# Loading an output projection's weights over the attention mask, and moving the wait for the attention's last store

**Profiler page.** The page is one execution under the profiler, slowest core; times in us unless marked ns, Lnnn a source line. Parts: engine busy times, 40 slices in busy tenths (PEclk is TensorE's granted clock), DMA queues, the critical chain, the costliest instruction groups (busy, mean ns, idle before and its releaser), DMA issues.

```text
span 2151.9 us, 36267 instructions
## 1 busy us (share of the span) xinstructions
PE 1962.8 (91%) x12064; PEld 1252.5 (58%) x12064; DVE 1464.3 (68%) x3928; ACT 1261.5 (59%) x3013; POOL 756.2 (35%) x632
## 2 busy tenths in 40 slices
PE   7978999999897669999999999988999999999999
PEld 4522333333234446777676676676777777767767
DVE  7778888888863557568568567556757756756855
ACT  4526666666664337647547646645754764764663
POOL 1033221121322466056146236335505604613620
PEclk9969999999999879999999999999999999999999
DMA  6667434535315620000000000023001000000000
GB/s 179 166 116 150 67 46 63 68 50 98 59 71 145 183 84 1 21 20 1 21 15 6 19 13 11 1 81 113 2 20 40 1 21 20 21 20 20 21 2 30
DMA packets 105447, 112.29 MB, mean 52 GB/s; under 512 B 49800, under 2 KB 84272, under 8 KB 104240
## 3 DMA queue, kind: packets, MB, share of 16 engines
q1 hardware_dynamic: 104688, 101.06, 20.7%
q0 software_dynamic: 576, 8.91, 1.1%
HBM read 67.21 MB, written 42.47 MB: 51 GB/s over the span
## 4 chain that ended last, share of the span: by engine, by line
PE 46%; ACT 6%; DVE 6%; issue 4%; POOL 3%; DVEq 0%; ACTq 0%; POOLq 0%
PE qkv_ps L1370 11%; PE s_ps L1416 5%; PE pt_ps L1487 5%; PE s_ps L1474 4%; PE o_ps L1512 3%; PE qkv_ps L1432 3%; POOL inv_norm L1841 2%; PE pt_ps L1474 2%; PE o_ps L1474 2%; ACT x_all L1686 2%; PE s_ps L1432 2%; PE pt_ps L1560 2%; PE o_ps L1560 2%; PE turn_ps L1396 2%; PE turn_ps L1496 1%
## 5 line engine op out<-in xcount | busy, mean ns | idle before, releaser
L690 ACT ACTIVATE probs<-st_ps 128x512 f32<-128x512 f32 (+3 forms) x768 | 330.0, 494 | 165.8 <-PE st_ps L595 165.3
L1370 PE MATMUL qkv_ps<-w_qkv,x_parts 128*128 128x512 f32 x1152 | 315.2, 419 | 32.8 <-DVE x_all L1933 19.6
L580 PE MATMUL s_ps<-k_stack,q_stack 96*128 96x512 bf16 (+3 forms) x768 | 242.5, 347 | 36.5 <-DVE piece_negmax L735 25.6
L1370 PEld LDWEIGHTS qkv_ps<-w_qkv,x_parts 128*128 128x128 f32 x1152 | 217.3, 197 | 85.6 <-issue 33.9
L735 DVE CUSTOM_DVE_ANT_0 att_in<-s_ps,causal 128x128 f32<-128x128 f32 (+3 forms) x512 | 233.6, 484 | 42.3 <-PE s_ps L580 42.1
L1956 DVE CUSTOM_DVE_ANT_0 x_all<-s_ps,band 128x256 f32<-128x256 f32 (+1 forms) x512 | 178.5, 402 | 113.6 <-PE s_ps L1416 112.8
L1686 ACT ACTIVATE x_all<-x_all,negmax 128x256 f32<-128x256 f32 (+1 forms) x512 | 249.4, 491 | 5.8 <-DVE negmax L1956 5.4
L595 PE MATMUL st_ps<-q_stack,k_stack 98*128 98x512 bf16 (+3 forms) x768 | 241.4, 335 | 12.3 <-ACT probs L690 10.1
L1708 ACT COPY att_in<-pt_ps 128x512 f32<-128x512 f32 (+1 forms) x256 | 143.2, 559 | 154.6 <-PE pt_ps L1487 153.3
L817 POOL TENSOR_SCALAR_AFFINE_SELECT probs<-probs 128x512 f32<-128x512 f32 x128 | 81.2, 634 | 415.0 <-ACT probs L690 415.0
L1849 POOL TENSOR_TENSOR x_all<-x_all,turn_by 128x512 f32<-128x512 f32 x128 | 179.9, 1425 | 99.0 <-PE turn_ps L1396 57.0
(11 more groups left out here) (150 smaller groups left out, 3396.6 us busy)
## 6 DMA issues: line engine op xcount, KB each, us to landing
qk_scratch<-parts SPq DMA_DIRECT2D x64, 192.0 KB, 2.8
q_stack<-qk_scratch SPq DMA_DIRECT2D x96, 128.0 KB, 6.7
k_stack<-qk_scratch SPq DMA_DIRECT2D x96, 128.0 KB, 7.2
w_ffn<-ffn_weights POOLq DMA_DIRECT2D x4, 2176.0 KB, 11.5
x_in<-xt_scratch SPq DMA_DIRECT2D x16, 512.0 KB, 4.1
ffn_weights<-w_high SPq DMA_DIRECT2D x2, 2176.0 KB, 7.6
ffn_weights<-w_raw SPq DMA_DIRECT2D x2, 2176.0 KB, 13.2
att_scratch<-att SPq DMA_DIRECT2D x32, 128.0 KB, 2.0
```

The costliest lines, as they stand in the source:

```text
L580: pe.matmul(s_ps[i % 3][:, 0:kw], q_stack[0:STK, slot, h, qt * P:(qt + 1) * P], k_stack[0:STK, slot, h, k0:k0 + kw], start=True, stop=True ...
L690: act.activation(probs[:, n % 3, h, q0:CH], st_ps[i % 3][:, q0:CH], ACT.Exp).then_inc(exp_done.sem, 1)
L1370: mm = pe.matmul(qkv_ps[:, part * CH:(part + 1) * CH], x_parts[:, w % XR, xp, k, :], w_qkv[:, wp, k, part * INNER:(part + 1) * INNER], sta ...
```

**Timings so far.**

| | us |
|---|---|
| median of 3 runs (lowest to highest) | 2152.83 (2150.84 to 2154.77) |
| profiled execution, its own time | 2153.61 |
| its span, first to last instruction | 2151.9 |
| TensorE (PE) busy | 1962.8 (91%) |
| VectorE (DVE) busy | 1464.3 (68%) |
| ScalarE (ACT) busy | 1261.5 (59%) |
| GpSimd (POOL) busy | 756.2 (35%) |
| mean granted TensorE clock | 0.967 |

**Reference program.**

```python
# first part: x = x + attn(layernorm(x))
q, k, v = proj(wq, bq), proj(wk, bk), proj(wv, bv)        # (b, 16, t, 16)
scores = jnp.einsum('bhqd,bhkd->bhqk', q, k) * scale
mask = jnp.triu(jnp.full((t, t), NEG, jnp.float32), k=1)
attn = jax.nn.softmax(scores + mask, axis=-1)
out = jnp.einsum('bhqk,bhkd->bhqd', attn, v)
out = out.transpose(0, 2, 1, 3).reshape(b, t, d)
x = x + (out @ wo + bo)
# second part: x = x + f(layernorm(x)); f is two layers, each
#   x = x + local_attention(qkv(shift(x))) @ wo2
#   x = x + (a * gelu(g)) @ w2 + b2,  a, g = split(layernorm(shift(x)) @ w1 + b1)
...
```

**Modification.**

`w_o` has no buffer of its own any more: it is a view of `causal`, which has the same size. It is loaded in `causal_attention`, after the last use of the mask, ahead of the eight loads of attention tiles. The semaphores for it and for the attention's stores are made once in `build` and handed to both functions. The wait for the stores at the end of the first block goes, and the load that first reads the fourth batch's output (tile 24) waits for them instead. TensorE waits for `w_o` at its first product, not ahead of its first transpose.

```diff
@@ causal_attention
-        att_stored = [sem(f"att_stored{c}") for c in range(NC)]
+        att_stored = out_in[4]
...
             def load_first_outputs():
-                att_tiles, att_in = out_in
+                att_tiles, att_in, w_o, w_o_in = out_in[0:4]
                 sp.wait_ge(piece_done.sem, when(piece_done, (B - 1, SLOTS - 1), NP * HG, NP * HG - 1))
+                sp.dma_start(w_o, a["wo"].rearrange("(k p) n -> p k n", p=P)).then_inc(w_o_in, 16)
                 for c in range(NC):
                     sp.wait_ge(att_stored[c], 16 * (NG + 1))
...
             load_first_outputs()
             store(B * NG - 1, 1)
             sp.wait_ge(w_stored, 32 * DEPTH)
-            for c in range(NC):
-                sp.wait_ge(att_stored[c], 16 * (B * NG + 1))
@@ project_causal
-        w_o = sb("w_o", [P, KD, D])
-        att, att_in = out_in
+        att, att_in, w_o, weights_in, att_stored = out_in
...
-        weights_in = sem("w_o_in")
...
-            sp.dma_start(w_o[:, :, :], a["wo"].rearrange("(k p) n -> p k n", p=P)).then_inc(weights_in, 16)
...
             def load(i):
                 b, t = i // NT, i % NT
+                if i == (B - 1) * NT:
+                    for s in att_stored:
+                        sp.wait_ge(s, 16 * (B * NG + 1))
                 sp.wait_ge(at_ready.sem, at_ready.of(b, t - AR))
...
-            pe.wait_ge(weights_in, 16)
...
             def project(b, t):
+                if b == 0 and t == 0:
+                    pe.wait_ge(weights_in, 16)
                 pe.wait_ge(att_t_ready.sem, att_t_ready.of(b, t))
@@ build
         out_in = [ctx.enter_context(nc.sbuf_tensor("att_in", [P, AR, NG, GF], F32)),
                   [ctx.enter_context(nc.semaphore(f"att_in{i}")) for i in range(AR)]]
+        out_in.append(causal[:, :].rearrange("p (k n) -> p k n", k=KD))
+        out_in.append(ctx.enter_context(nc.semaphore("w_o_in")))
+        out_in.append([ctx.enter_context(nc.semaphore(f"att_stored{c}")) for c in range(NC)])
```

**Predicted.** The prediction took the store's wait and the weights' load, in series at the seam, to set the pause; removing both gave 2152.83 - 4.4 = 2148.4 us, with a little for the clock 2148.3, range 2145.0 to 2151.3 eight times in ten.

**Effect.** The edit hardly moved the run time (-0.16%).

| | before | after |
|---|---|---|
| median, us (18 runs each) | 2153.02 (2148.47 to 2155.99) | 2149.24 (2145.89 to 2151.77) |
| profiled execution, its own time | 2153.61 | 2149.65 |
| its span | 2151.9 | 2147.9 |
| mean granted clock | 0.967 | 0.967 |

The ratio is 0.9984, with a 95% interval of 0.9978 to 0.9991: faster by 1.9 to 4.7 us. The medians differ by 3.8 us.

A forecast was written before the change was run, and what follows sets the result against it.

The forecast's parts named there:

- Two waits in series, both removed: Seam between causal attention and output projection: 1.6 us for the last store to land, 2.76 us from weights' issue to use.
- The crossing between the blocks: From attention's block to the projection's: about 0.5 us stays after the store's issue (0.36 us), so TensorE starts at 668.8.
- likelier branch: Whole kernel: faster by over 0.2%, below 2148.5 us, chance 0.52; within 0.2% had 0.42.
- The early transfers end in time: Before the seam: weights ahead of eight tile loads delay their end about 1.2 us, to about 665.5, still ahead of it.
- The moved wait costs nothing: Store wait moved to the load of tile 24, some tens of us later, where it should cost nothing.
- The clock at the seam neither gives nor takes: After the seam: same half-clock stretch expected, until 3.8 us after TensorE's new start, so nothing gained or lost.
- extra "up to 1 us" from a shorter pause: Clock at the seam: a shorter pause could win up to 1 us.
- Everything behind shifts: Behind the seam: everything depends on it and shifts by the same amount, 4.3 to 4.4 us; projection keeps its pace.
- The way to the slower side: Longer or one more half-clock stretch: 10 us costs about 5 us, met twice about 2158 us; slower by over 0.2%: 0.06.

**Why the prediction came out as it did.**

**The cause.** The kernel became faster by 3.8 us in the median (2153.02 to 2149.24; by the ratio 1.9 to 4.7 us). It did so because two waits in series between the causal attention and its projection went: the wait for the last store to land, and the load of the projection's weights. From the issue of the last store to TensorE's first transpose of the projection it was 5.20 us before and 1.46 us after, 3.74 us less. With only the store's wait put back the start came at 3.12 us and the median at 2150.72; with only the load put back, at 3.65 us and 2150.77, both beside 2152.63 for the kernel before in the same session. And with the weights loaded four times in series in the kernel before, the start came 7.81 us later and the median 8.6 us later (2161.25; by the ratio 5.6 to 11.6): time at this seam reaches the end.

**Two waits in series, both removed: right.** The forecast gave the store's wait 1.6 us; putting it back cost 1.66. It gave the load 2.76 us from issue to use; putting it back cost 2.19. There the load took 2.83 us, and 0.64 of them ran beside TensorE's own crossing into the block, which shows once the load is gone.

**The crossing between the blocks: mis-sized.** This is the term that missed. The forecast put it at "about 0.5 us", and so TensorE's start at 668.8 and the gain of the seam at 4.3 to 4.4 us. That is what SyncE took in the kernel before, from the end of its last wait to its first issue in the new block (670.38 - 667.94 - 0.36 - 1.6 = 0.48), but the engine that has to start is TensorE. It took 1.10 us from the end of the store's issue (667.89) to its first transpose (668.99): three semaphore increments that it gives to the others stand first, between 668.4 and 668.7. With GpSimd giving them the start came 0.45 us earlier. So the gain at the seam was 3.74 us. The forecast time of 2148.3 us was 0.9 us too low, of which this term is 0.6. Single executions of the changed kernel spread over 5.9 us, so the time alone would not have shown it. The forecast's likelier branch, a time lower by more than 0.2% (chance 0.52), was narrowly missed: the ratio was 0.9984.

**The early transfers end in time: right.** The forecast had them end at about 665.5. Their share was 1.18 from 664 to 665 and 0.07 in the next microsecond.

**The moved wait costs nothing: right.** In the trace after the change SyncE waits for none of these stores in the projection.

**The clock at the seam neither gives nor takes: right for this change, not as a rule.** The forecast expected half clock (1.2 of 2.4 GHz) until 3.8 us after TensorE's start, as before. It was 3.9 us. With one of the two parts put back, or the increments moved, it was 4.1 to 4.4 us, and a pause stretched by three more loads left half clock for 6.2 us after the start. The forecast's extra "up to 1 us" from a shorter pause did not show: the clock still fell to half, at about 666 us, while TensorE ran the last transposes of the attention, which took 0.90 us in place of 0.79.

**Everything behind shifts: right, as far as the medians tell.** The median fell by 3.8 us where the seam shrank by 3.74, and grew by 8.6 where four loads in series stretched the seam by 7.8. From the first transpose to the end of the span it was 1478.8 us before and 1478.9 after; with a scatter of up to 3.5 us between executions this close match is partly luck.

**The way to the slower side.** The forecast named a longer stretch at half clock. In the run with four loads there was one (6.2 us after the start), and no cost of it stands out from the scatter (1477.8 us behind the seam). Later stretches at half clock exist too. In the profiled executions before and after, the mean clock from 700 to 730 us was 0.89, about 6.6 us at half; with either part put back it was 1.00. What such a stretch costs is at most about half its length, an estimate of 3.3 us, nearly as much as the gain. Both of the first two executions met it, so it does not make the difference between them.

The Trainium skill, "DMA: Bandwidth & Descriptors", in its section on the anatomy of one DMA, gives a fixed cost of about 2.0 us and a term for the bytes, in a fit for the path that GpSimd issues, and says that the fixed part is mostly the receipt from the memory written. For 256 KB an estimate from its formula is 2.6 us. These transfers are SyncE's, not GpSimd's; the traces come close all the same: 256 KB took 2.76 us from issue to use, and each further load of a series of four added 2.60 us. What the fixed part consists of, no run here shows.

**Left open.** Single executions differ behind the seam by up to 3.5 us (1476.0 us with the load put back, 1479.5 with the increments moved). So none of the spans by itself, only medians and the positions at the seam, carries the cause. The two shortest, 1476.0 and 1476.1 us with the load or the store's wait put back, are those without the half clock from 700 to 730 us; whether that is the reason, and whether the moment at which the projection starts decides on such a stretch, stays open. The 11-run medians of the two partial kernels fit the sum, but the interval of one of them (0.9985 to 1.0002) includes no change, and their single times overlap those of the changed kernel. So how the gain divides between the two parts is read from the positions at the seam. Of TensorE's crossing, 0.65 us remained with the increments moved; about 0.4 us of it is the engines' meeting at the block's end, the rest was not taken apart.

**What to carry to other kernels.**

Where two blocks meet and nothing computes, read the waits one after another. A small load costs most of its latency there (2.19 of 2.83 us in this case), and so does the wait for a last store that only its reader needs (1.66 us). Load over a buffer that is dead by then, and move the store's wait to the first load that reads it. What then remains is each engine's own path through the crossing: take it from the engine that must start, not from the one that issues the transfers, and look for increments that stand ahead of its first work.

**What the runs showed of the hardware.**

- A semaphore increment that stands by itself on TensorE's queue is recorded with 51 ns, one on GpSimd's with 17; the three increments cost 0.45 us of TensorE's start, about 0.15 us each.
- A load of 256 KB from issue to use took 2.76 us alone and 2.83 us with a store of 128 KB in flight: the store hardly hindered the load.
- After a pause the clock returned to full 3.8 us (before), 3.9 us (after), 4.3 us (store's wait back), 4.1 us (load back), 4.4 us (increments moved) and 6.2 us (four loads) after TensorE's start.
- The clock fell to half while TensorE still ran the attention's last transposes in the kernel before (at about 666.7 us, by a mean of 0.85 from 666 to 667; the transposes ended at 667.2) and in the changed one (666.1, by a mean of 0.53; ended at 666.8). With the store's wait put back it fell about 1.4 us after they had ended (668.0, by a mean of 0.52 from 668 to 669; ended at 666.7), with the load put back 1.7 us after (667.7, by a mean of 0.86 from 667 to 668; ended at 666.0).
